# Routed expert steps of one transformer block: for 128-token steps the tokens become the stationary operand, gate and up stream as 256 columns, and the result is transposed back

## The chip, the cores and the metric

The kernel runs on one core of one Trainium2 chip. The metric is the device time of one launch in microseconds (us). The core has five instruction queues that run side by side and meet only at semaphores: TensorE (PE, matmuls, with a separate row PEld for its weight loads), VectorE (DVE), ScalarE (ACT), GpSimd (POOL) and SyncE (SP). Each takes its instructions strictly in the order in which the program lists them.

## What is computed

One block on x of shape 4 x 256 x 256: a modulation from c, a masked attention with 16 heads, and then an expert layer on its 1,024 tokens. The change is in the expert layer:

```
scores = sigmoid(tokens @ w_router.T)             # 1024 x 8
topk_w, topk_i = top_k(scores, 2)                 # two experts for each token
topk_w = topk_w / sum(topk_w)
gate = silu(einsum('th,eih->tei', xt, wg))        # h = 256, i = 640
up   = einsum('th,eih->tei', xt, wu)
expert_out = einsum('tei,ehi->teh', gate * up, wd)
out = einsum('te,teh->th', comb, expert_out)      # + two shared experts for all tokens
```

All is float32. The kernel writes each operand as a high part (fp32r) and a low part, the rest, and each product as three matmuls: high by high, high by low, low by high.

## The kernel before, in words

The kernel first does modulation, attention and the two shared experts (until about 242 us of the span), and sorts the 2,048 (token, expert) pairs into slots. Then come 15 **steps**, each with the tokens of one expert alone: 8 wide steps of 256 tokens (odd = 0) and 7 single steps of 128 tokens (odd = 1), in the order wide, single, wide, and so on, the last one wide. The steps k = 0 to 14 run in a hardware loop of wide and single in turn; here W stands for a wide step, S for the single step behind it, and W' for the next wide step. A number behind the letter is one of the IT = 5 tiles of 128 hidden units.

For each tile the work is this chain:

- gate-up (PE, `step_gate_up`, L1014): before, the stationary operand is 128 x 128 of the gate or up weights and the tokens stream. Two parts (gate, up) x two halves of the 256 channels x three products = 12 matmuls, of 256 columns in a wide step, of 128 in a single one. The result has hidden units on the partitions, tokens along the row.
- silu (ACT, L1226) of the gate into `r_f`, one of a ring of two.
- mul (DVE, L1604): `r_f` times the up part in PSUM.
- high (ACT, L1230): `r_hi` from `r_f`. low (DVE, L1631): `r_lo` = `r_f` - `r_hi`.
- down (PE, `step_down`, L1027): `r_hi` and `r_lo` are stationary, the 256 columns of the down weights stream; three products for each 128 tokens, so 6 matmuls wide and 3 single. It waits for the tile's low (`s_ral`, L1029).

Beside these the weights of the tiles to come are split: w_hi (ACT, L1228, one tile of 128 x 768) and w_lo (DVE, L1612). There is one buffer for each tile number, so the split for a tile of the next step comes after this step's down of it: PE runs gate-up LEAD = 3 tiles ahead of down, and ACT issues one split for each gate-up that has ended, behind its silu; DVE follows. Within a step, the split behind silu i is for tile i + 2 of the same step where i < 3, and for tile i - 3 of the next step where i is 3 or 4. Gate-up waits for its tile's w_lo (`s_wlo`, L1018).

The order that each queue is given within a step, for i = 0 to 4:

- PE: the transposes of the next step's tokens (4 for a wide step, 2 for a single one, L970), then down i, gate-up i + 3 (of the next step where that is past 4).
- ACT: silu i, w_hi, high i; behind i = 2 also the tokens' high part (L1166).
- DVE: mul i, low i - 1 (the last low of the step before where i = 0), w_lo; behind i = 2 the tokens' low part (L1531), behind i = 3 `step_out` of the step before (L1625: scales the down results in PSUM into `y_out`, one instruction for 128 tokens). POOL adds `y_out` into DRAM by indirect DMA.

Of the kernel before, what the change touches and what calls it, by code (L numbers as in the profile page):

```python
# [7 lines left out]
P = 128  # L8
# [3 lines left out]
KC = C // P  # L12
GH = 4
G = H // GH
E, NSH, I = 8, 2, 640
IT = I // P
# [8 lines left out]
SW = 2 * P  # L25
PAIRS = TOPK * T // SW
SINGLES = E - 1
STEPS = PAIRS + SINGLES
# [21 lines left out]
def adaln_block_kernel(nc, x, c_t, wmod, wqk, bqk, low_rows, wv, bv, wo, bo, wr, experts, shared, out):  # L50
    fp32 = mybir.dt.float32
# [12 lines left out]
    with ctx:  # L64
# [3 lines left out]
        def sem(name):  # L68
            return ctx.enter_context(nc.semaphore(name))
# [262 lines left out]
        s_rau = sem("s_rau")  # L332
        s_rah = sem("s_rah")
        s_ral = sem("s_ral")
        s_rdn = sem("s_rdn")
        s_yo = sem("s_yo")
        s_shg = sem("s_shg")
# [429 lines left out]
        def _(pe):  # L767
# [246 lines left out]
            def step_gate_up(k, i, odd):  # L1014

                if i == 0:
                    pe.wait_ge(s_xtl, k + 1)
                pe.wait_ge(s_wlo, (k + NSH) * IT + i + 1)  # L1018
                for part in range(2):
                    pairs = []  # L1020
                    for c in range(KC):
                        w = slice((part * KC + c) * P, (part * KC + c + 1) * P)
                        pairs += three(w_hi[:, i, w], w_lo[:, i, w], xt_hi[odd][:, c, 0:WIDE[odd]], xt_lo[odd][:, c, 0:WIDE[odd]])
                    last = products(pe, ps[:, i, part * SW:part * SW + WIDE[odd]], pairs)
                last.then_inc(s_rgu, 1)

            def step_down(k, i, odd):  # L1027

                pe.wait_ge(s_ral, k * IT + i + 1)  # L1029
                if i == 0:  # L1030
                    pe.wait_ge(s_yo, k + 1)
                d = slice(2 * KC * P, WC)
                for t in range(WIDE[odd] // P):
                    a = slice(t * P, (t + 1) * P)
                    last = products(pe, ps[:, 5 + odd, t * C:(t + 1) * C],
                                    three(r_hi[:, i, a], r_lo[:, i, a], w_hi[:, i, d], w_lo[:, i, d]),
                                    start=i == 0 and t == 0, stop=i == IT - 1, skip=True)
                last.then_inc(s_rdn, 1)

            def step_products(k, odd, last=False):  # L1040

                for i in range(IT):
                    step_down(k, i, odd)
                    if i + LEAD < IT:
                        step_gate_up(k, i + LEAD, odd)
                    elif not last:
                        step_gate_up(k + 1, i + LEAD - IT, 1 - odd)


            for i in range(LEAD):  # L1050
                if i == 1:
                    down(NSH * UE - 1)
                step_gate_up(0, i, 0)

            pe.wait_ge(s_sh, 2)
            with pe.Fori(0, STEPS // 2) as pair:
                for odd in range(2):
                    k = pair * 2 + odd

                    step_tokens(k + 1, 1 - odd, 7)  # L1060
                    step_products(k, odd)
            step_products(STEPS - 1, 0, last=True)

        @block.scalar
        def _(act):
# [147 lines left out]
            def step_hidden(k, odd, first=False, last=False):  # L1213
                for i in range(IT):
                    ring = (odd + i) % 2


                    step_k, tile = (k, i + IT - LEAD) if i < LEAD else (k + 1, i - LEAD)
                    split = not (first and tile < LEAD and i < LEAD) and (i < LEAD or not last)
                    if i == (1 if first else 0) or i == LEAD and not last:  # L1220
                        eid = act.value_load(step_i[0:1, ds(step_k, 1)], min_val=0, max_val=E - 1)

                    act.wait_ge(s_rgu, k * IT + i + 1)
                    if not first or i >= 2:
                        act.wait_ge(s_ral, k * IT + i - 1)
                    act.activation(r_f[:, ring, 0:WIDE[odd]], ps[:, i, 0:WIDE[odd]], ACT.Silu).then_inc(s_rsilu, 1)  # L1226
                    if split:
                        act.activation(w_hi[:, tile, :], next_weights(2, eid, tile), ACT.Copy).then_inc(s_wh, 1)  # L1228
                    act.wait_ge(s_rau, k * IT + i + 1)
                    act.activation(r_hi[:, i, 0:WIDE[odd]], r_f[:, ring, 0:WIDE[odd]], ACT.Copy).then_inc(s_rah, 1)  # L1230
                    if i == 2 and not last:
                        step_tokens_high(k + 1, 1 - odd, 7)

            step_hidden(0, 0, first=True)
            with act.Fori(0, STEPS // 2 - 1) as pair:
                for odd in (1, 0):
                    step_hidden(pair * 2 + (2 - odd), odd)
            step_hidden(STEPS - 2, 1)
            step_hidden(STEPS - 1, 0, last=True)
        @block.vector  # L1240
        def _(dve):
            dve.sem_inc(s_at, 1)
# [353 lines left out]
            def step_hidden(k, odd, pair=None, first=False, last=False):  # L1596
                for i in range(IT):
                    ring = (odd + i) % 2
                    step_k, tile = (k, i + IT - LEAD) if i < LEAD else (k + 1, i - LEAD)
                    split = not (first and tile < LEAD and i < LEAD) and (i < LEAD or not last)  # L1600
                    if i == (1 if first else 0) or i == LEAD and not last:
                        eid = dve.value_load(step_i[0:1, ds(step_k, 1)], min_val=0, max_val=E - 1)
                    dve.wait_ge(s_rsilu, k * IT + i + 1)
                    dve.tensor_tensor(r_f[:, ring, 0:WIDE[odd]], r_f[:, ring, 0:WIDE[odd]], ps[:, i, SW:SW + WIDE[odd]],  # L1604
                                      ALU.mult).then_inc(s_rau, 1)
                    if i >= 1:
                        hidden_low(k, odd, i - 1)
                    elif not first:
                        hidden_low(k - 1, 1 - odd, IT - 1)
                    if split:  # L1610
                        dve.wait_ge(s_wh, (step_k + NSH) * IT + tile + 1)
                        dve.tensor_tensor(w_lo[:, tile, :], next_weights(2, eid, tile), w_hi[:, tile, :].bitcast(fp32),  # L1612
                                          ALU.subtract).then_inc(s_wlo, 1)
                    if i == 2 and not last:
                        step_tokens_low(k + 1, 1 - odd, 7)
                    if i == 3 and not first:
                        step_out(pair, 1 - odd)

            def step_out(pair, odd):
                dve.wait_ge(s_rdn, (pair * 2 + odd + 1) * IT)  # L1620
# [8 lines left out]
            def hidden_low(k, odd, i):  # L1629
                dve.wait_ge(s_rah, k * IT + i + 1)  # L1630
                dve.tensor_tensor(r_lo[:, i, 0:WIDE[odd]], r_f[:, (odd + i) % 2, 0:WIDE[odd]],  # L1631
                                  r_hi[:, i, 0:WIDE[odd]].bitcast(fp32), ALU.subtract).then_inc(s_ral, 1)

            step_hidden(0, 0, first=True)
            dve.wait_ge(s_of, 16)
            with dve.Fori(0, STEPS // 2 - 1) as pair:
                for odd in (1, 0):
                    step_hidden(pair * 2 + (2 - odd), odd, pair)
            step_hidden(STEPS - 2, 1, SINGLES - 1)
            step_hidden(STEPS - 1, 0, SINGLES - 1, last=True)  # L1640
            hidden_low(STEPS - 1, 0, IT - 1)
            step_out(PAIRS - 1, 0)


# [51 lines left out]
```

## Time and profile before

| what | value |
|---|---|
| median of 3 runs | 417.37 us (415.19 to 419.41) |
| the profiled execution | 417.6 us |
| its span, first to last instruction | 415.9 us |
| around the span | 1.7 us |
| busy: PE, DVE, ACT, POOL | 88%, 69%, 55%, 27% of the span |
| mean granted TensorE clock | 0.958 of 2.4 GHz |

The profile is of one execution. Busy shares are of the whole span, which holds stages with different limits. A matmul's duration in a row is from its own start until its result is out; matmuls overlap, so what one costs in a stream is the distance between starts.

### The profile page before, as it was taken

The numbers are of one execution on the slowest core, as the hardware profiler recorded it, in microseconds if no ns is written. First come the engines' busy times: TensorE is split into PE (matmuls) and PEld (weight loads), VectorE is DVE, ScalarE is ACT, GpSimd is POOL, SyncE is SP. The second block draws the span as 40 slices with busy tenths as digits, with TensorE's granted clock in tenths as the row PEclk, the third lists the DMA queues.
The fourth block names the chain that finished last, engine by engine and source line by source line (L and its number), as shares of the span: only waits on it lengthen the run. The fifth ranks groups of instructions, "written<-read, shape, count | busy, mean of one in ns | idle before, by whom it ended". The sixth has DMA issues, their size and how long they took to land.

```text
span 415.9 us, 8156 instructions
## 1 busy us (share of the span) xinstructions
PE 364.6 (88%) x2744; PEld 318.7 (77%) x2744; DVE 286.1 (69%) x643; ACT 227.4 (55%) x520; POOL 110.5 (27%) x124
## 2 busy tenths in 40 slices
PE   2654899999989699999899989999999999999940
PEld 2652477686867588888688789999999999999940
DVE  4723686879798854256962486888888888888820
ACT  1505376857779523464222556767676767676610
POOL 5303023400000100000076341434343434343433
PEclk9995899999999899999989999999999999999995
DMA  7457587754940099975072418232322233232262
GB/s 270 172 172 235 175 294 261 211 140 135 272 143 2 0 359 334 418 275 233 0 259 85 84 47 119 47 68 49 64 48 65 49 65 49 64 48 65 33 146 25
DMA packets 36353, 58.03 MB, mean 140 GB/s; under 512 B 6516, under 2 KB 32372, under 8 KB 34904
## 3 DMA queue, kind: packets, MB, share of 16 engines
q1 hardware_dynamic: 27112, 44.02, 31.3%
q0 software_dynamic: 6832, 11.33, 14.3%
q10 hardware_dynamic: 2384, 2.36, 1.9%
q8 instruction: 14, 0.23, 0.2%
q14 instruction: 11, 0.09, 0.1%
HBM read 41.87 MB, written 16.87 MB: 141 GB/s over the span
## 4 chain that ended last, share of the span: by engine, by line
PE 56%; DVE 17%; DMA 7%; ACT 6%; POOL 6%; issue 5%; ACTq 1%; POOLq 0%; DVEq 0%
PE ps L674 43%; POOL slots_x L582 4%; PE ps L842 3%; DVE nmax L1316 2%; PE ps L824 2%; PE ps L829 2%; PE ps L858 2%; ACT w_hi L1228 2%; DVE w_lo L1612 2%; DMA wmod_first<-in_wmod 2%; POOL acc L600 2%; DMA slots_x<-x_all,slot_i 2%; DVE p_t L1323 1%; DMA st_k<-k_dram 1%; PE ps L970 1%
## 5 line engine op out<-in xcount | busy, mean ns | idle before, releaser
L1612 DVE TENSOR_TENSOR w_lo<-w_raw,w_hi 128x768 fp32r<-128x768 f32 x72 | 68.9, 957 | 10.8 <-ACT w_hi L1228 7.6
L600 POOL DMA_INDIRECT acc<-y_out,of_slot x23 | 36.7, 1595 | 93.6 <-DVE y_out L1625 91.1
L1228 ACT ACTIVATE w_hi<-w_raw 128x768 fp32r x72 | 60.3, 837 | 0.0
L1226 ACT ACTIVATE r_f<-ps 128x256 f32<-128x256 f32 (+1 forms) x75 | 25.0, 334 | 47.2 <-PE ps L674 44.7
L674 PE MATMUL ps<-xt_hi,w_hi 128*128 128x256 f32 x160 | 47.6, 297 | 0.7
L674 PE MATMUL ps<-xt_hi,w_lo 128*128 128x256 f32 x160 | 45.3, 283 | 0.0
L674 PE MATMUL ps<-xt_lo,w_hi 128*128 128x256 f32 x160 | 45.2, 283 | 0.0
L1097 ACT ACTIVATE p_sb<-ps,nmax 128x256 f32<-128x256 f32 (+1 forms) x128 | 43.5, 440 | 0.4 <-DVE nmax L1316 0.4
L674 PE MATMUL ps<-xt_lo_odd,w_hi 128*128 128x128 f32 x140 | 38.6, 275 | 0.0
L674 PE MATMUL ps<-xt_hi_odd,w_lo 128*128 128x128 f32 x140 | 38.5, 275 | 0.0
L1316 DVE TENSOR_REDUCE nmax<-ps 128x2 f32<-128x256 f32 x64 | 32.5, 548 | 8.3 <-PE ps L829 8.0
L1604 DVE TENSOR_TENSOR r_f<-r_f,ps 128x256 f32<-128x256 f32 (+1 forms) x75 | 26.7, 356 | 15.1 <-ACT r_f L1226 14.9
L674 PE MATMUL ps<-w_hi,r_hi 128*128 128x256 f32 x115 | 35.3, 307 | 2.0 <-DVE r_lo L1631 1.8
L674 PE MATMUL ps<-xt_hi_odd,w_hi 128*128 128x128 f32 x140 | 36.7, 262 | 0.2 <-DVE w_lo L1612 0.2
L1548 DVE TENSOR_TENSOR act_f<-act_f,ps 128x512 f32<-128x512 f32 x20 | 13.7, 686 | 30.3 <-ACT act_f L1176 30.3
L674 PEld LDWEIGHTS ps<-xt_hi,w_hi 128*128 128x128 f32 x160 | 30.5, 191 | 5.0 <-DVE w_lo L1612 4.7
L674 PE MATMUL ps<-h_hi,w_hi 128*128 128x512 f32 x80 | 32.7, 408 | 0.0
L1176 ACT ACTIVATE act_f<-ps 128x512 f32<-128x512 f32 x20 | 11.9, 596 | 37.6 <-PE ps L674 37.4
L674 PE MATMUL ps<-w_lo,r_hi 128*128 128x256 f32 x115 | 32.5, 282 | 0.0
L674 PE MATMUL ps<-w_hi,r_lo 128*128 128x256 f32 x115 | 32.4, 282 | 0.0
L674 PE MATMUL ps<-h_lo,w_hi 128*128 128x512 f32 x80 | 32.1, 401 | 0.0
L674 PE MATMUL ps<-h_hi,w_lo 128*128 128x512 f32 x80 | 31.9, 398 | 0.0
(248 smaller groups left out, 1009.2 us busy)
## 6 DMA issues: line engine op xcount, KB each, us to landing
w_raw<-in_experts SPq DMA_DIRECT2D x8, 1920.0 KB, 12.4
st_q<-q_dram SPq DMA_DIRECT2D x32, 128.0 KB, 3.2
w_raw<-in_shared SPq DMA_DIRECT2D x2, 1920.0 KB, 9.8
st_k<-k_dram SPq DMA_DIRECT2D x24, 128.0 KB, 3.2
slots_x<-zeros SPq DMA_DIRECT2D x8, 260.0 KB, 4.5
xg<-slots_x SPq DMA_DIRECT2D x8, 256.0 KB, 3.0
k_dram<-c_hik SPq DMA_DIRECT2D x12, 128.0 KB
x_all<-in_x SPq DMA_DIRECT2D x4, 256.0 KB, 4.6
```

The costliest lines, as they stand in the source:

```text
L582: pool.indirect_dma_start(slots_x[:, :], bass.IndirectOffsetOnAxis(ap=slot_i[j][:, n:n + 1], axis=0), x_all[:, n, :], None).then_inc(s_sca ...
L600: pool.indirect_dma_start(acc[:, :], bass.IndirectOffsetOnAxis(ap=of_slot[:, block, AT_TOKEN - C:AT_TOKEN - C + 1].bitcast(i32), axis=0), ...
L674: last = pe.matmul(dst, a, m, start=start and j == 0, stop=stop and j == len(pairs) - 1, skip_group_check=skip)
L842: last = pe.transpose(ps[:, 4 + j // 3, (j % 3) * P:(j % 3 + 1) * P], p_sb[:, U % SR, j * P:(j + 1) * P], ident[:, :])
L1097: last = act.activation(p_sb[:, U % SR, o:o + (qt + 1) * P], ps[:, 2 * (U % 2) + i, QK[qt]:QK[qt] + (qt + 1) * P], ACT.Exp, bias=nmax[:, U ...
L1176: act.activation(act_f[:, u % 2, :], ps[:, u % 2, :], ACT.Silu).then_inc(s_silu, 1)
L1226: act.activation(r_f[:, ring, 0:WIDE[odd]], ps[:, i, 0:WIDE[odd]], ACT.Silu).then_inc(s_rsilu, 1)
L1228: act.activation(w_hi[:, tile, :], next_weights(2, eid, tile), ACT.Copy).then_inc(s_wh, 1)
L1316: last = dve.tensor_reduce(nmax[:, U % MR, 2 * qt:2 * qt + 2], ps[:, 2 * (U % 2):2 * (U % 2) + 2, QK[qt]:QK[qt] + (qt + 1) * P], AX.X, ALU ...
L1548: dve.tensor_tensor(act_f[:, u % 2, :], act_f[:, u % 2, :], ps[:, 2 + u % 2, :], ALU.mult).then_inc(s_au, 1)
L1604: dve.tensor_tensor(r_f[:, ring, 0:WIDE[odd]], r_f[:, ring, 0:WIDE[odd]], ps[:, i, SW:SW + WIDE[odd]], ALU.mult).then_inc(s_rau, 1)
L1612: dve.tensor_tensor(w_lo[:, tile, :], next_weights(2, eid, tile), w_hi[:, tile, :].bitcast(fp32), ALU.subtract).then_inc(s_wlo, 1)
```

## The change

Wide steps keep their products. For a single step:

- gate-up has the 128 tokens stationary (`xt_hi[1]`, `xt_lo[1]`), and gate and up of one tile stream together as one operand of 2 x 128 columns: two halves of the channels x three products = 6 matmuls of 256 columns. The result has tokens on the partitions: gate in columns 0 to 127, up in 128 to 255 of the tile's bank.
- silu and mul are as before, on this layout. Then PE transposes `r_f` back into columns 256 to 383 of the bank (`single_back`, one matmul of 128 columns, waits for mul by `s_rau`, and reports on `s_rtr`).
- high reads the transposed result from PSUM; low reads it from PSUM too.
- The order moves: high i and low i are issued two tiles later than silu i (at i + 2, `single_high(pair, i - 2)` on ACT behind silu, `single_low(pair, i - 2)` on DVE behind mul and ahead of w_lo); those of tile 3 stand behind the step's last split, those of tile 4 in the next wide step's tile 0. PE has `single_back` 0 ahead of the tokens' transposes and `single_back` i + 1 ahead of down i.
- silu i of a single step now waits for the back-transpose of tile i - 2, where it waited for low i - 2. The loops are written out as wide and single bodies.

The core of the diff (added lines; the removed functions are those printed above; eight leading spaces are cut):

```diff
@@ -1011,18 +1012,33 @@
             step_tokens(0, 0, 0)
         if u >= 1 and u + 1 not in (LG_AT, RK_AT):
             down(u - 1)
+    def wide_gate_up(pair, i):
         if i == 0:
+            pe.wait_ge(s_xtl, pair * 2 + 1)
+        pe.wait_ge(s_wlo, (pair * 2 + NSH) * IT + i + 1)
         for part in range(2):
             pairs = []
             for c in range(KC):
                 w = slice((part * KC + c) * P, (part * KC + c + 1) * P)
+                pairs += three(w_hi[:, i, w], w_lo[:, i, w], xt_hi[0][:, c, :], xt_lo[0][:, c, :])
+            last = products(pe, ps[:, i, part * SW:(part + 1) * SW], pairs)
         last.then_inc(s_rgu, 1)
+    def single_gate_up(pair, i):
+        if i == 0:
+            pe.wait_ge(s_xtl, pair * 2 + 2)
+        pe.wait_ge(s_wlo, (pair * 2 + 1 + NSH) * IT + i + 1)
+        pairs = []
+        for c in range(KC):
+            hi, lo = (part[:, i, 0:2 * KC * P].rearrange("p (g c w) -> p g c w", g=2, c=KC)[:, :, c, :] for part in (w_hi, w_lo))
+            pairs += three(xt_hi[1][:, c, 0:P], xt_lo[1][:, c, 0:P], hi, lo)
+        products(pe, ps[:, i, 0:2 * P], pairs).then_inc(s_rgu, 1)
+    def single_back(pair, i):
+        pe.wait_ge(s_rau, (pair * 2 + 1) * IT + i + 1)
+        pe.transpose(ps[:, i, SW:SW + P], r_f[:, (1 + i) % 2, 0:P], ident[:, :]).then_inc(s_rtr, 1)
...
     with pe.Fori(0, STEPS // 2) as pair:
+        step_tokens(pair * 2 + 1, 1, 7)
+        for i in range(IT):
+            step_down(pair * 2, i, 0)
+            if i + LEAD < IT:
+                wide_gate_up(pair, i + LEAD)
+            else:
+                single_gate_up(pair, i + LEAD - IT)
+        single_back(pair, 0)
+        step_tokens(pair * 2 + 2, 0, 7)
+        for i in range(IT):
+            if i + 1 < IT:
+                single_back(pair, i + 1)
+            step_down(pair * 2 + 1, i, 1)
+            if i + LEAD < IT:
+                single_gate_up(pair, i + LEAD)
+            else:
+                wide_gate_up(pair + 1, i + LEAD - IT)
+    for i in range(IT):
+        step_down(STEPS - 1, i, 0)
+        if i + LEAD < IT:
+            wide_gate_up(PAIRS - 1, i + LEAD)
...
+    def split_high(eid, tile):
+        act.activation(w_hi[:, tile, :], next_weights(2, eid, tile), ACT.Copy).then_inc(s_wh, 1)
+    def wide_hidden(pair, first=False, last=False):
         for i in range(IT):
             if i == (1 if first else 0) or i == LEAD and not last:
+                eid = act.value_load(step_i[0:1, ds(pair * 2 + i // LEAD, 1)], min_val=0, max_val=E - 1)
+            act.wait_ge(s_rgu, pair * 2 * IT + i + 1)
+            if i >= 2:
+                act.wait_ge(s_ral, pair * 2 * IT + i - 1)
+            elif not first:
+                act.wait_ge(s_rtr, pair * IT + i - 1)
+            act.activation(r_f[:, i % 2, :], ps[:, i, 0:SW], ACT.Silu).then_inc(s_rsilu, 1)
+            if i == 0 and not first:
+                single_high(pair - 1, IT - 1)
+            if i >= LEAD and not last:
+                split_high(eid, i - LEAD)
+            if i < LEAD and not (first and i == 0):
+                split_high(eid, i + IT - LEAD)
+            act.wait_ge(s_rau, pair * 2 * IT + i + 1)
+            act.activation(r_hi[:, i, :], r_f[:, i % 2, :], ACT.Copy).then_inc(s_rah, 1)
             if i == 2 and not last:
+                step_tokens_high(pair * 2 + 1, 1, 7)
+    def single_high(pair, i):
+        act.wait_ge(s_rtr, pair * IT + i + 1)
+        act.activation(r_hi[:, i, 0:P], ps[:, i, SW:SW + P], ACT.Copy).then_inc(s_rah, 1)
+    def single_hidden(pair):
+        for i in range(IT):
+            if i in (0, LEAD):
+                eid = act.value_load(step_i[0:1, ds(pair * 2 + 1 + i // LEAD, 1)], min_val=0, max_val=E - 1)
+            act.wait_ge(s_rgu, (pair * 2 + 1) * IT + i + 1)
+            if i >= 2:
+                act.wait_ge(s_rtr, pair * IT + i - 1)
+            else:
+                act.wait_ge(s_ral, pair * 2 * IT + i + IT - 1)
+            act.activation(r_f[:, (1 + i) % 2, 0:P], ps[:, i, 0:P], ACT.Silu).then_inc(s_rsilu, 1)
+            if i >= 2:
+                single_high(pair, i - 2)
+            split_high(eid, (i + IT - LEAD) % IT)
+            if i == 2:
+                step_tokens_high(pair * 2 + 2, 0, 7)
+        single_high(pair, IT - 2)
+    wide_hidden(0, first=True)
     with act.Fori(0, STEPS // 2 - 1) as pair:
...
+    def split_next(k, eid, tile):
+        dve.wait_ge(s_wh, (k + NSH) * IT + tile + 1)
+        dve.tensor_tensor(w_lo[:, tile, :], next_weights(2, eid, tile), w_hi[:, tile, :].bitcast(fp32),
+                          ALU.subtract).then_inc(s_wlo, 1)
+    def wide_hidden(pair, first=False, last=False):
         for i in range(IT):
             if i == (1 if first else 0) or i == LEAD and not last:
...
+                eid = dve.value_load(step_i[0:1, ds(pair * 2 + i // LEAD, 1)], min_val=0, max_val=E - 1)
+            dve.wait_ge(s_rsilu, pair * 2 * IT + i + 1)
+            dve.tensor_tensor(r_f[:, i % 2, :], r_f[:, i % 2, :], ps[:, i, SW:2 * SW], ALU.mult).then_inc(s_rau, 1)
+            if i >= 1:
+                wide_low(pair, i - 1)
+            elif not first:
+                single_low(pair - 1, IT - 1)
+            if i >= LEAD and not last:
+                split_next(pair * 2 + 1, eid, i - LEAD)
+            if i < LEAD and not (first and i == 0):
+                split_next(pair * 2, eid, i + IT - LEAD)
+            if i == 2 and not last:
+                step_tokens_low(pair * 2 + 1, 1, 7)
+            if i == 3 and not first:
+                step_out(pair - 1, 1)
+    def single_hidden(pair):
+        for i in range(IT):
+            if i in (0, LEAD):
+                eid = dve.value_load(step_i[0:1, ds(pair * 2 + 1 + i // LEAD, 1)], min_val=0, max_val=E - 1)
+            dve.wait_ge(s_rsilu, (pair * 2 + 1) * IT + i + 1)
+            dve.tensor_tensor(r_f[:, (1 + i) % 2, 0:P], r_f[:, (1 + i) % 2, 0:P], ps[:, i, P:2 * P],
                               ALU.mult).then_inc(s_rau, 1)
+            if i == 0:
+                wide_low(pair, IT - 1)
+            if i >= 2:
+                single_low(pair, i - 2)
+            split_next(pair * 2 + 1 + i // LEAD, eid, (i + IT - LEAD) % IT)
+            if i == 2:
+                step_tokens_low(pair * 2 + 2, 0, 7)
+            if i == 3:
+                step_out(pair, 0)
...
+    def wide_low(pair, i):
+        dve.wait_ge(s_rah, pair * 2 * IT + i + 1)
+        dve.tensor_tensor(r_lo[:, i, :], r_f[:, i % 2, :], r_hi[:, i, :].bitcast(fp32), ALU.subtract).then_inc(s_ral, 1)
+    def single_low(pair, i):
+        dve.wait_ge(s_rah, (pair * 2 + 1) * IT + i + 1)
+        dve.tensor_tensor(r_lo[:, i, 0:P], ps[:, i, SW:SW + P], r_hi[:, i, 0:P].bitcast(fp32), ALU.subtract).then_inc(s_ral, 1)
+    wide_hidden(0, first=True)
     dve.wait_ge(s_of, 16)
```

## Rows read from the trace of the kernel before

**Rows 1.** Busy time by window, one period of a wide and a single step.
```profile
core 0: us, PE busy (x) PEld busy (x) DVE busy (x) ACT busy (x) POOL busy (x), PEclk, DMA share, GB/s
...
300.30:321.08 20.78, 20.68 (x173) 20.08 (x172) 17.63 (x36) 14.03 (x32) 7.97 (x6) 1.00 0.30 57
```

**Rows 2.** Who waited for whom, 300.3 to 321.08: total us, times, longest.
```profile
ACT r_f L1226 <- PE ps L674: 6.3, 10, 0.9
...
DVE w_lo L1612 <- ACT w_hi L1228: 1.4, 5, 0.4
...
PEld ps L674 <- DVE w_lo L1612: 0.7, 3, 0.3
```

**Rows 3.** Timeline of PE, single step to wide step: start, duration, line, tiles.
```profile
302.25 0.34 PE L674 MATMUL ps<-w_hi,r_hi 128*128 128x256 f32 x1
...
304.61 0.39 PE L674 MATMUL ps<-xt_hi,w_hi 128*128 128x256 f32 x1
304.83 0.28 PE L674 MATMUL ps<-xt_lo,w_hi 128*128 128x256 f32 x1
...
306.15 0.28 PE L674 MATMUL ps<-w_hi,r_hi 128*128 128x256 f32 x1
...
310.26 0.38 PE L970 MATMUL ps<-ident,xg 128*128 128x128 f32 x2
...
315.68 0.27 PE L674 MATMUL ps<-xt_hi_odd,w_lo 128*128 128x128 f32 x1
...
316.68 0.28 PE L674 MATMUL ps<-xt_hi_odd,w_lo 128*128 128x128 f32 x1
```

**Rows 4.** Timeline of ACT in the same period.
```profile
301.24 0.30 ACT L1230 ACTIVATE r_hi<-r_f 128x128 fp32r<-128x128 f32 x1
301.44 0.59 ACT L1166 ACTIVATE xt_hi<-ps 128x512 fp32r<-128x512 f32 x1
302.44 0.28 ACT L1226 ACTIVATE r_f<-ps 128x128 f32<-128x128 f32 x1 [0.41 <-PE ps L674]
302.62 0.84 ACT L1228 ACTIVATE w_hi<-w_raw 128x768 fp32r x1
303.35 0.30 ACT L1230 ACTIVATE r_hi<-r_f 128x128 fp32r<-128x128 f32 x1
...
310.46 0.38 ACT L1226 ACTIVATE r_f<-ps 128x256 f32<-128x256 f32 x1 [0.63 <-PE ps L674]
310.74 0.84 ACT L1228 ACTIVATE w_hi<-w_raw 128x768 fp32r x1
```

**Rows 5.** Timeline of DVE in the same period.
```profile
302.36 0.68 DVE L1531 TENSOR_TENSOR xt_lo<-ps,xt_hi 128x512 fp32r<-128x512 f32 x1
302.96 0.28 DVE L1604 TENSOR_TENSOR r_f<-r_f,ps 128x128 f32<-128x128 f32 x1
303.16 0.28 DVE L1631 TENSOR_TENSOR r_lo<-r_f,r_hi 128x128 fp32r<-128x128 f32 x1
303.60 0.96 DVE L1612 TENSOR_TENSOR w_lo<-w_raw,w_hi 128x768 fp32r<-128x768 f32 x1 [0.15 <-ACT w_hi L1228]
304.47 0.87 DVE L1625 SCALAR_TENSOR_TENSOR y_out<-ps,of_slot,gate_rows 128x256 f32<-128x256 f32 x2
305.26 0.28 DVE L1604 TENSOR_TENSOR r_f<-r_f,ps 128x128 f32<-128x128 f32 x1
...
310.87 0.42 DVE L1604 TENSOR_TENSOR r_f<-r_f,ps 128x256 f32<-128x256 f32 x1 [0.25 <-ACT r_f L1226]
311.21 0.42 DVE L1631 TENSOR_TENSOR r_lo<-r_f,r_hi 128x256 fp32r<-128x256 f32 x1
```

**Rows 6.** Busy and clock by window around a PE wait in the shared stage.
```profile
204.00:205.00 1.00, 0.00 (x0) 0.00 (x0) 1.00 (x3) 0.79 (x2) 0.00 (x0) 1.00 0.00 0
205.00:206.00 1.00, 0.30 (x2) 0.30 (x3) 0.93 (x5) 0.32 (x1) 0.00 (x0) 1.00 0.00 0
...
208.00:210.00 2.00, 2.00 (x6) 1.56 (x5) 1.99 (x4) 0.63 (x1) 1.21 (x1) 0.50 0.01 4
```

More of the change, by code:

```diff
@@ L334, in adaln_block_kernel @@
         s_ral = sem("s_ral")
+        s_rtr = sem("s_rtr")
         s_rdn = sem("s_rdn")
@@ L1022, in step_gate_up @@
                         w = slice((part * KC + c) * P, (part * KC + c + 1) * P)
-                        pairs += three(w_hi[:, i, w], w_lo[:, i, w], xt_hi[odd][:, c, 0:WIDE[odd]], xt_lo[odd][:, c, 0:WIDE[odd]])
-                    last = products(pe, ps[:, i, part * SW:part * SW + WIDE[odd]], pairs)
+                        pairs += three(w_hi[:, i, w], w_lo[:, i, w], xt_hi[0][:, c, :], xt_lo[0][:, c, :])
+                    last = products(pe, ps[:, i, part * SW:(part + 1) * SW], pairs)
                 last.then_inc(s_rgu, 1)
+            def single_gate_up(pair, i):
[10 more added lines that the diff above has]
+                pe.transpose(ps[:, i, SW:SW + P], r_f[:, (1 + i) % 2, 0:P], ident[:, :]).then_inc(s_rtr, 1)
             def step_down(k, i, odd):
@@ L1038, in step_down @@
                 last.then_inc(s_rdn, 1)
[L1040 to L1047, printed above, removed]
             for i in range(LEAD):
@@ L1052, in _ @@
                     down(NSH * UE - 1)
-                step_gate_up(0, i, 0)
+                wide_gate_up(0, i)
             pe.wait_ge(s_sh, 2)
             with pe.Fori(0, STEPS // 2) as pair:
[L1057 to L1062, printed above, removed]
+                step_tokens(pair * 2 + 1, 1, 7)
[19 more added lines that the diff above has]
+                    wide_gate_up(PAIRS - 1, i + LEAD)
         @block.scalar
@@ L1211, in _ @@
                            ACT.Copy).then_inc(s_sh, 1)
-            def step_hidden(k, odd, first=False, last=False):
+            def split_high(eid, tile):
+                act.activation(w_hi[:, tile, :], next_weights(2, eid, tile), ACT.Copy).then_inc(s_wh, 1)
+            def wide_hidden(pair, first=False, last=False):
                 for i in range(IT):
-                    ring = (odd + i) % 2
-                    step_k, tile = (k, i + IT - LEAD) if i < LEAD else (k + 1, i - LEAD)
-                    split = not (first and tile < LEAD and i < LEAD) and (i < LEAD or not last)
@@ L1220, in step_hidden @@
                     if i == (1 if first else 0) or i == LEAD and not last:
[L1221 to L1228, printed above, removed]
@@ L1229, in step_hidden @@
-                    act.wait_ge(s_rau, k * IT + i + 1)
-                    act.activation(r_hi[:, i, 0:WIDE[odd]], r_f[:, ring, 0:WIDE[odd]], ACT.Copy).then_inc(s_rah, 1)
-                    if i == 2 and not last:
-                        step_tokens_high(k + 1, 1 - odd, 7)
-            step_hidden(0, 0, first=True)
+                        eid = act.value_load(step_i[0:1, ds(pair * 2 + i // LEAD, 1)], min_val=0, max_val=E - 1)
[4 more added lines that the diff above has]
+                        act.wait_ge(s_rtr, pair * IT + i - 1)
@@ L1235, in _ @@
+            wide_hidden(0, first=True)
             with act.Fori(0, STEPS // 2 - 1) as pair:
[L1236 to L1239, printed above, removed]
+                single_hidden(pair)
+                wide_hidden(pair + 1)
+            single_hidden(SINGLES - 1)
+            wide_hidden(PAIRS - 1, last=True)
         @block.vector
@@ L1594, in _ @@
             last.then_inc(s_sh, 1)
-            def step_hidden(k, odd, pair=None, first=False, last=False):
+            def split_next(k, eid, tile):
[3 more added lines that the diff above has]
+            def wide_hidden(pair, first=False, last=False):
                 for i in range(IT):
-                    ring = (odd + i) % 2
-                    step_k, tile = (k, i + IT - LEAD) if i < LEAD else (k + 1, i - LEAD)
-                    split = not (first and tile < LEAD and i < LEAD) and (i < LEAD or not last)
@@ L1601, in step_hidden @@
                     if i == (1 if first else 0) or i == LEAD and not last:
-                        eid = dve.value_load(step_i[0:1, ds(step_k, 1)], min_val=0, max_val=E - 1)
-                    dve.wait_ge(s_rsilu, k * IT + i + 1)
-                    dve.tensor_tensor(r_f[:, ring, 0:WIDE[odd]], r_f[:, ring, 0:WIDE[odd]], ps[:, i, SW:SW + WIDE[odd]],
-                                      ALU.mult).then_inc(s_rau, 1)
[L1606 to L1617, printed above, removed]
+                        eid = dve.value_load(step_i[0:1, ds(pair * 2 + i // LEAD, 1)], min_val=0, max_val=E - 1)
@@ L1627, in step_out @@
                 last.then_inc(s_yo, 1)
[L1629 to L1634, printed above, removed]
+            def wide_low(pair, i):
[5 more added lines that the diff above has]
+            wide_hidden(0, first=True)
             dve.wait_ge(s_of, 16)
             with dve.Fori(0, STEPS // 2 - 1) as pair:
[L1637 to L1641, printed above, removed]
+                single_hidden(pair)
+                wide_hidden(pair + 1)
+            single_hidden(SINGLES - 1)
+            wide_hidden(PAIRS - 1, last=True)
+            wide_low(PAIRS - 1, IT - 1)
             step_out(PAIRS - 1, 0)
```

4 lines of the change are left out of this document (1 added, 3 removed).

## The prediction

> **What bounds the kernel now.** I read the page's busy shares first, then the windows, the waits and the timelines of the routed stage, which is all that the change touches. A wide and a single step repeat every 20.78 us; seven such periods fit between 237.8 and 383.4 us. In one period PE is busy 20.68 of 20.78 us, DVE 17.63, ACT 14.03, at full clock [rows 1]. ACT's silu waits 6.3 us for PE, PE waits 0.7 us in all for w_lo, and never for a low [rows 2]. So PE is the bound, by a small margin: its waits sit at the seam to the wide step, where it has run out of queued work before DVE has split the weights.
>
> **Prices.** A matmul of 128 streamed columns costs 111 ns from start to start (9 between 315.68 and 316.68), one of 256 columns 120 ns (11 between 304.83 and 306.15): half the columns save almost nothing. A transpose costs 0.11 us (two are 0.38 us with the last one's 0.27 of latency). After a wait the first matmul takes 0.22 in place of 0.12 (304.61 to 304.83), so each stop costs 0.10 more [rows 3]. ACT, start to start: silu 0.18 single, 0.28 wide; w_hi 0.73; high 0.20 single [rows 4]. DVE: mul and low 0.20 single, 0.34 wide; w_lo 0.87; the wide tokens' low 0.60; `step_out` of a wide step 0.79 [rows 5]. Handoffs: silu starts 0.19 after the gate-up's last matmul has made room on PE (302.25 to 302.44), mul 0.03 after silu's end; w_lo starts 0.98 after w_hi (302.62 to 303.60), PE 1.01 after w_lo (303.60 to 304.61), and so I let a down start 0.05 after the low's 0.28 us are over, 0.33 after its start [rows 3 to 5].
>
> **What the change takes from PE.** Per single tile, 12 x 0.111 = 1.33 us of gate-up go and 6 x 0.120 = 0.72 come, plus 0.11 for the transpose back: 0.50 less, 2.5 us in a period of five such tiles. By work alone PE then has 105 + 30 = 135 matmuls of 256 columns (16.2 us) and 11 transposes (1.2 us): 17.4 us. DVE and ACT keep the same instructions on tiles of the same size; high and low now read PSUM, as silu and mul of that size do at the same 0.28 us [rows 4, 5], so I price that at nothing. It could cost up to 0.1 us each, 1 us a period, or gain none. The two-piece stream (gate and up lie 256 columns apart) shows in no row. No row suggests a gain below 0.11 us; I take the 0.12 of the 256-column row and keep, as an upper end, twice that.
>
> The Trainium skill (TensorE: Matmul & The Clock Gate, Back-to-back issue gap) gives about 81 ns per matmul in a stream of loads and 128-column matmuls. By it the sixty removed matmuls would be worth 4.9 us in a period, not 6.7, and PE's gain 1.8 us smaller. The trace has 111 ns and decides.
>
> **What the change adds to the path.** The low of a single tile i used to stand at i + 1, one long gate-up earlier than PE asked for it. Now low i stands on DVE behind mul i + 2, and that needs silu i + 2, hence the end of gate-up i + 2. On PE, down i is the next thing behind that gate-up but for one back-transpose of 0.11 us (and four token transposes at i = 0). So PE ends a gate-up, and then sits through silu, mul and low of 0.19 + 0.31 + 0.20 + 0.33 = 1.03 us with 0.11 us of work. Behind the waiting down stand gate-up i + 3, and behind it the next silu and the next split: everything. Walk one period with these prices, 0 at the wide step's start on PE (tokens' transposes; silu W2 then starts at 0.19):
>
> PE does the two transposes and down W0 until 0.94, gate-up W3 until 2.38, down W1, gate-up W4 until 4.54, down W2, gate-up S0 until 5.98, down W3 until 6.70. Gate-up S1 needs its w_lo: silu W4 4.74, w_hi 5.02, w_lo 6.00, ready 7.01: **wait 0.31**. It ends at 7.83, down W4 at 8.55, gate-up S2 at 9.27 (its w_lo, at DVE 7.41, is in time).
>
> Back-transpose 0, four token transposes and back-transpose 1 take until 9.94. Silu S2 waits also for back-transpose 0, whose result is out 0.3 after its start, and starts at 9.58; DVE is in w_lo S3 until 10.06, mul then, low S0 10.26, ready 10.59: **wait 0.65**. Down S0 until 11.05, gate-up S3 until 11.77, back-transpose until 11.88. Silu 11.97; mul 12.41, behind w_lo and the tokens' low; low S1 12.61, ready 12.94: **wait 1.06**. Down S1 until 13.40, gate-up S4 until 14.12, transpose until 14.23. Silu 14.32; mul only at 14.99, behind w_lo of W'0 (13.33 to 14.20) and `step_out` (0.79); low S2 15.19, ready 15.52: **wait 1.29**. Down S2 until 15.98, gate-up W'0 until 17.42, transpose, down S3 until 17.89, gate-up W'1 until 19.33, down S4 until 19.69. Gate-up W'2 needs w_lo: silu 17.62, high S4 17.90, w_hi 18.10, w_lo 19.08, ready 20.09: **wait 0.40**. It ends at 21.63, and the next period starts.
>
> Waits 3.7 us, five restarts 0.5, work 17.4: 21.6 us for 20.78, so +0.85 us a period. The seven periods make +6.0 us; the last wide step and the tail behind it are the same instructions. In the profiled execution that is 417.6 + 6.0 = 423.6 us, which stands 0.2 above the median of 417.37, no more than the runs scatter. The clock (below) can only add, so I say 424. Within 1%, about 4 us, counts as no change, the least that a measurement of this kernel can tell.
>
> **Rivals.**
>
> 1. The lows arrive in time and PE collects its gain (faster). Then what sets the period is the chain that each split hangs on, from one gate-up's end to the start of the second one behind it: silu, w_hi, w_lo, with a high ahead of w_hi in places. Through W2, W4, S1, S3 and W'0 five links at 0.19 + 0.28 (0.18 behind a single tile) + 0.98 + 1.01, about 2.4 us, and two highs of 0.20 are 12.5 us, the gate-ups themselves 5.8: 18.3 us, 18.8 with restarts. 7 x 2.0 = 14 us less, 404 us. Against it: no row has silu, mul and low done within 0.11 us of a gate-up's end. It decides for this rival if PE could run the gate-up behind the waiting down first. The Trainium skill (TensorE: Matmul & The Clock Gate, step-by-step part) says of PE's reorder window that only weight loads are pulled ahead and the matmuls stay in program order; by that rule this rival is out. The rows bear it out: gate-ups and downs alternate in the listed order [rows 3].
>
> 2. A wash. The same waits, each some 0.25 us shorter than I make them, because DVE and ACT hand over faster than the starts that I measured on busy engines. Five of them take 1.2 us off 21.6, and the kernel ends within 4 us of where it was, 415 to 421.
>
> 3. The clock falls. In the shared stage PE stood still through 204 to 205 us and most of 205 to 206, and from 207 to 210 us it had 1.2 GHz in place of 2.4 [rows 6]. The single step now has two stops of 1.1 and 1.3 us with only 1.3 us of work between them. Each such fall would put some 3 us of matmuls at half rate, of which about 1.5 us are lost. Twice in seven periods is +3 (427), every time +10 (434). It decides if the granted clock is under 1.00 in windows after 260 us.
>
> 4. The two-piece stream costs twice the price: 0.72 us more on each of 35 gate-ups is 25 us of PE, of which the waits for w_lo (0.7 us a period) and the cover of the splits take back some 5: 444.
>
> **How the numbers follow.** The walk as it is, 422 to 426: 0.50. The clock on top, 426 to 434: 0.16. The wash: 0.18. Faster, around 404, also any of the ground between: 0.12. The dear stream: 0.04. So faster by over 1% 0.12, within 1% 0.18, slower by over 1% 0.70. The range from 416 to 430 leaves out the first and last of these and half of the clock's.
>
> **What would show it.** After the change a period from one wide step's token transposes to the next is 21.6 us, PE busy in about 18 of it. The waits gain a line that was not there, PE or PEld for DVE `r_lo`, three in each single step, some 3 us in a period and 20 in all, the longest at tile 2 behind `step_out`. PE's wait for w_lo stays near 0.7 us a period. The matmuls `w_hi` by `xt_hi_odd` are 128x256 and 0.12 us apart. I am wrong if the period is under 20.6, if the waits for `r_lo` are under 1.5 us in a period, or if the clock's tenths fall.

## The result, and the profile after the change

The changed kernel takes 429.28 us (median of 4 runs, 425.47 to 430.82) where the kernel before took 416.82 (4 runs, 415.19 to 419.41): 1.027 times as long, 95% interval 1.023 to 1.031. The forecast was 424 with a range of 416 to 430, on the right side and too small. The profiled execution took 428.8 us with a span of 427.1, 11.2 us more than before. One of the three signs that I had named for being wrong came true: the clock's tenths fall in one of the periods read (0.93 in the second row below).

PE got less to do, as intended: 354.2 us busy for 364.6. One period of a wide and a single step, from one wide step's two token transposes to the next, by window (columns as in [rows 1]; the first an undisturbed period, the second the sixth):

```profile
core 0: us, PE busy (x) PEld busy (x) DVE busy (x) ACT busy (x) POOL busy (x), PEclk, DMA share, GB/s
315.52:337.57 22.05, 19.20 (x148) 17.71 (x147) 17.52 (x35) 13.77 (x32) 7.85 (x6) 1.00 0.30 55
359.66:383.04 23.38, 20.56 (x149) 19.08 (x147) 17.49 (x35) 13.77 (x32) 7.88 (x6) 0.93 0.27 51
```

The period was 20.78 us [rows 1] and is 22.05 to 22.16 where the clock stays at 1.00. DVE and ACT do the same work as before. PE has 148 matmuls for 173 and stands still for nearly 3 us. Who waited for whom in the first of these windows:

```profile
PEld ps L675 <- DVE r_lo L1700: 3.1, 3, 1.3
...
PE ps L675 <- DVE r_lo L1700: 2.4, 3, 1.0
...
DVE w_lo L1644 <- ACT w_hi L1235: 1.8, 5, 0.5
PEld ps L675 <- DVE w_lo L1644: 1.0, 3, 0.6
```

The first two lines are new against [rows 2]: three times in each single step PE waits for the low of a single tile (L1700). On the timeline of PE they are the downs S0, S1 and S2, and behind them a gate-up of the wide step that waits for its split (its low part, w_lo):

```profile
303.15 0.27 PE L1041 MATMUL ps<-ident,r_f 128*128 128x128 f32 x1
303.26 0.60 PE L971 MATMUL ps<-ident,xg 128*128 128x128 f32 x4
303.69 0.27 PE L1041 MATMUL ps<-ident,r_f 128*128 128x128 f32 x1
304.31 0.39 PE L675 MATMUL ps<-w_hi,r_hi 128*128 128x256 f32 x1 [0.34 <-DVE r_lo L1700]
...
306.78 0.39 PE L675 MATMUL ps<-w_hi,r_hi 128*128 128x256 f32 x1 [1.02 <-DVE r_lo L1700]
307.00 0.28 PE L675 MATMUL ps<-w_lo,r_hi 128*128 128x256 f32 x1
...
307.24 0.29 PE L675 MATMUL ps<-w_hi,xt_hi_odd 128*128 128x256 f32 x1
307.37 0.28 PE L675 MATMUL ps<-w_lo,xt_hi_odd 128*128 128x256 f32 x1
...
307.96 0.27 PE L1041 MATMUL ps<-ident,r_f 128*128 128x128 f32 x1
309.28 0.39 PE L675 MATMUL ps<-w_hi,r_hi 128*128 128x256 f32 x1 [1.05 <-DVE r_lo L1700]
...
311.18 0.27 PE L1041 MATMUL ps<-ident,r_f 128*128 128x128 f32 x1
...
313.99 0.38 PE L675 MATMUL ps<-xt_hi,w_hi 128*128 128x256 f32 x1 [0.39 <-DVE w_lo L1644]
```

The idle time in brackets counts from the modelled end of the matmul before, so the room on PE was about 0.15 us larger. The single gate-up is six matmuls of 256 columns from 307.24 to 307.96: 0.12 us each, as in [rows 3], although the streamed operand is in two pieces.

The 11.2 us of the profiled execution lie here. The two transposes of the first wide step start 0.96 us later than before (246.46 for 245.50), in stages that the change does not touch. Over the kernels of this document that start scatters by 4 us (244.39 to 248.52), so this part is no effect that can be counted on. From there to the two transposes of the seventh wide step it is 136.6 us for 127.1: 1.6 us more in the first period (24.81 for 23.19; it is the longest in both kernels), 1.3 to 1.4 in each of the next four, and 2.6 in the sixth, of which a fall of the clock has 1.3. What lies behind has the other 0.7.

### The profile page after: what moved, and what is told of

It is laid out like the page before. It is cut to its first block, busy times and chain, and to the rows that moved or that the text cites. A ratio compares the mean times of both kernels' runs of the same rounds, so it can differ in the third digit from the quotient of the medians.

```text
span 427.1 us, 7843 instructions
## 1 busy us (share of the span) xinstructions
PE 354.2 (83%) x2569; PEld 302.3 (71%) x2569; DVE 285.4 (67%) x643; ACT 225.7 (53%) x520; POOL 110.7 (26%) x124
## 4 chain that ended last, share of the span: by engine, by line
PE 51%; DVE 23%; ACT 9%; issue 7%; DMA 4%; ACTq 1%; POOL 1%; DVEq 1%; POOLq 0%
PE ps L675 39%; DVE w_lo L1644 4%; PE ps L843 3%; ACT w_hi L1235 3%; DVE nmax L1362 2%; DVE y_out L1690 2%; PE ps L825 2%; PE ps L830 2%; PE ps L859 2%; DVE r_lo L1696 2%; DMA wmod_first<-in_wmod 2%; DMA st_k<-k_dram 1%; DVE p_t L1369 1%; DMA k_dram<-c_hik 1%; DVE act_f L1594 1%
## 5 line engine op out<-in xcount | busy, mean ns | idle before, releaser
L675 PE MATMUL ps<-w_hi,r_hi 128*128 128x256 f32 x115 | 37.4, 325 | 19.6 <-DVE r_lo L1700 16.9
L675 PEld LDWEIGHTS ps<-w_hi,r_hi 128*128 128x128 f32 x115 | 21.9, 190 | 26.2 <-DVE r_lo L1700 21.8
L1246 ACT ACTIVATE r_f<-ps 128x256 f32<-128x256 f32 x40 | 15.4, 385 | 35.1 <-PE ps L675 21.9
L825 PE MATMUL ps<-mask_r,ident_r 128*128 128x384 f32 x64 | 19.7, 391 | 14.6 <-DMA st_k<-k_dram 12.0
L583 POOL DMA_INDIRECT slots_x<-x_all,slot_i x16 | 16.9, 1054 | 56.5 <-DVE r_c_high L1508 52.0
L675 PEld LDWEIGHTS ps<-xt_lo,w_hi 128*128 128x128 f32 x160 | 31.1, 195 | 0.0
```

The lines of the kernel that those rows point to most:

```text
L583: pool.indirect_dma_start(slots_x[:, :], bass.IndirectOffsetOnAxis(ap=slot_i[j][:, n:n + 1], axis=0), x_all[:, n, :], None).then_inc(s_sca ...
L825: pe.matmul(ps[:, 2 * (U % 2) + i, 0:3 * P], ident_r[:, :], mask_r[:, :], start=True, stop=False, skip_group_check=True)
L1246: act.activation(r_f[:, i % 2, :], ps[:, i, 0:SW], ACT.Silu).then_inc(s_rsilu, 1)
```

## The experiments

Each kernel is an edit of the changed kernel or of the one before; ratios are to the kernel before, measured on the same chip in the same rounds.

**One tile late in place of two.** On ACT and DVE high and low of tile i - 1 stand behind silu and mul i; PE transposes tile i back behind gate-up i + 1.

```diff
# ACT and DVE, single_hidden
-                    if i >= 2:
-                        single_high(pair, i - 2)
+                    if i >= 1:
+                        single_high(pair, i - 1)
...
-                        single_low(pair, i - 2)
+                        single_low(pair, i - 1)
# PE, behind a wide step's gate-ups of S1 and S2, and in the single step:
+                        if i + LEAD - IT >= 1:
+                            single_back(pair, i + LEAD - IT - 1)
...
-                        single_back(pair, i + 1)
+                    if i + LEAD <= IT:
+                        single_back(pair, i + LEAD - 1)
```

> The changed kernel with high and low of a single tile one tile behind its silu in place of two; PE's back-transpose of tile i moves up behind gate-up i + 1 for that. Nothing is left out. Theory (the late low holds PE): down i no longer needs silu and mul of the gate-up just ended, so the 3.1 us of waits for r_lo in each single step fall under 0.5 us, the period goes from 22.1 us to between 18.8 (the split chain) and 19.8 us, and the kernel to 405 to 411 us, below the kernel before. Rival (in the new layout ACT and DVE are simply too late, with the transpose in their chain, whatever the order): the waits move to w_lo or to the transposes and the period stays over 21 us, 420 us or more.

Measured: 411.25 us (6 runs), ratio 0.988 (0.985 to 0.990). One period by window, and the waits of PE in it:

```profile
308.05:327.99 19.94, 19.14 (x149) 17.85 (x148) 17.33 (x36) 13.72 (x32) 7.88 (x7) 1.00 0.33 59
```

```profile
PEld ps L675 <- DVE w_lo L1644: 1.8, 5, 0.5
...
PE ps L675 <- DVE w_lo L1644: 0.7, 3, 0.3
```

There is no line for a low any more. With the same layout and the same instructions, 18 us have gone from the kernel. So the order was what made the change slow, and the layout is a gain. The period is 0.1 us above the range and the total just past its end. The waits for w_lo went from 1.0 to 1.8 us: what PE waits for is now the splits.

**The old layout with the new order.** To see the order alone, the kernel before gets it: high and low of a single tile two tiles behind its silu, with a ring of three buffers of its own.

```diff
# ACT; DVE's mul and low alike
+                    if odd:
+                        if i == 0:
+                            act.wait_ge(s_acc, 16)
+                        if i >= 3:
+                            act.wait_ge(s_ral, k * IT + i - 2)
+                        act.activation(r_s[i % 3], ps[:, i, 0:P], ACT.Silu).then_inc(s_rsilu, 1)
+                        if i >= 2:
+                            late_high(k, i - 2)
```

> The kernel before, with its old layout, no back-transposes and its long single gate-ups, but with high and low of a single tile two tiles behind its silu, as in the changed kernel (the single tiles have a ring of three buffers of their own for it). Nothing is left out. Theory (the order alone costs): waits for r_lo of some 0.6, 1.0 and 1.1 us in each single step, 2.5 to 3 us, of which up to 0.8 replace waits for w_lo; period 22.5 to 23.3 us, kernel 430 to 435 us. Rival (the new layout or its transposes cost): the kernel stays within 3 us of 417.

Measured: 461.01 us (4 runs), ratio 1.106 (1.102 to 1.111), well above both. The period by window:

```profile
306.12:331.49 25.37, 23.16 (x174) 22.59 (x172) 17.29 (x35) 13.91 (x32) 7.92 (x6) 0.87 0.26 47
```

The rival is out: the order slows the old layout even more than the new one. But 4.6 us in a period are more than waits can explain, and the clock column has 0.87. The total says less than the period, since the first period is this experiment's own. It takes 36.9 us, some 11 more than the later ones: the ring's memory waits for a DMA (`s_acc`), PE stands still for 5.2 us until 259.95, and the granted clock is 0.50 from 258 to 276 us.

**The same with PE kept busy.** Extra matmuls on small bf16 tiles, whose results are not used, stand ahead of the downs that wait.

```diff
+                    if odd and i == 0:
+                        pe.wait_ge(s_yo, k + 1)
+                    if odd:
+                        for _ in range((4, 7, 7, 0, 0)[i]):
+                            pe.matmul(ps[:, 6, SW:SW + P], ones[:, :], upper[:, :], start=False, stop=True, skip_group_check=True)
                     step_down(k, i, odd)
```

Ahead of the first of them PE also waits until `step_out` is done with that bank (`s_yo`); in the trace no wait of PE there ends with it. The kernel of the next filled experiment has the same line.

> The kernel before with the lows of single tiles two tiles late (as in the run of that order above, with its 5 us stop in front of the first single step, which comes from where its ring lies), and 18 extra small matmuls on PE where it waits for them. Theory (the late lows cost 3 us a period by themselves, and the fall of the clock that they bring 1.6 us more): the clock stays at 1.00, and the period goes from 25.4 to 23.8 us, the kernel from 461 to 447 us. Rival (the late order costs all 4.6 us a period itself): 25 us or more.

Measured: 447.01 us (4 runs), ratio 1.068 (1.061 to 1.075).

```profile
306.46:329.90 23.44, 21.89 (x192) 21.15 (x191) 17.78 (x35) 13.91 (x32) 8.74 (x6) 1.00 0.29 50
```

14 us less by doing more, nearly all of it behind the first period, which has the stop and the low clock in this kernel too (35.9 us, mean clock 0.71). In the five periods from 283.0 to 400.3 us the granted clock is 1.00. The late lows by themselves cost 23.44 - 20.78 = 2.7 us a period; the lower clock that they brought cost the other 1.9. (0.87 over 25.4 us is about twice the half-rate time of the changed kernel's sixth period, 0.93 over 23.4 us. The other periods of the unfilled kernel behind the first show 0.81 to 0.93, and take 24.8 to 27.0 us.)

**Where the walk was short: the loop's turn.** Set beside the walk of the prediction, the stretch from the four token transposes to the two of the next wide step takes 12.26 us for the 12.25 walked. The other stretch, from the two to the four, takes 9.84 us for 9.38. Its trace on ACT and DVE shows a silu S0 0.76 us behind gate-up S0's room on PE (321.48), and everything behind it:

```profile
321.25 0.41 ACT L1254 ACTIVATE r_hi<-r_f 128x256 fp32r<-128x256 f32 x1
322.24 0.28 ACT L1271 ACTIVATE r_f<-ps 128x128 f32<-128x128 f32 x1 [0.57 <-PE ps L675]
```

```profile
321.50 0.96 DVE L1644 TENSOR_TENSOR w_lo<-w_raw,w_hi 128x768 fp32r<-128x768 f32 x1
322.74 0.29 DVE L1671 TENSOR_TENSOR r_f<-r_f,ps 128x128 f32<-128x128 f32 x1 [0.28 <-ACT r_f L1271]
322.94 0.42 DVE L1696 TENSOR_TENSOR r_lo<-r_f,r_hi 128x256 fp32r<-128x256 f32 x1
323.42 0.96 DVE L1644 TENSOR_TENSOR w_lo<-w_raw,w_hi 128x768 fp32r<-128x768 f32 x1
```

Here the loops of both queues jump back. The next two kernels move the jump by one step, on ACT alone and on both:

```diff
-            with act.Fori(0, STEPS // 2 - 1) as pair:
-                single_hidden(pair)
-                wide_hidden(pair + 1)
-            single_hidden(SINGLES - 1)
+            single_hidden(0)
+            with act.Fori(0, STEPS // 2 - 1) as pair:
+                wide_hidden(pair + 1)
+                single_hidden(pair + 1)
```

> The changed kernel with only ACT's loop turned by one step; DVE's loop stays. Theory (it is ACT's own turn that makes silu S0 late): silu S0 starts 0.2 to 0.3 us after gate-up S0 has ended in place of 0.76, and undisturbed periods are 21.75 us, as with both loops turned. Rival (DVE's turn has a part in it): 21.9 to 22.1 us.

> The changed kernel with the loops of ACT and DVE turned by one step: the first single step stands ahead of the loop, and the loop holds a wide and then a single step, so that the loop's end falls on the seam from single to wide, where ACT waits 1.9 us for PE anyway. The same instructions otherwise. Theory (silu S0 is 0.56 us late because ACT's queue turns its loop there, and that holds w_lo of S2 and gate-up S2): the period falls by 0.4 to 0.5 us from 22.1 us, the kernel by 3 us. Rival (silu S0 is late for another reason, the load of the expert's number or a semaphore): no change, within 1 us.

Measured: ACT alone 429.67 us (4 runs, 1.027, 1.020 to 1.034), both 428.72 (6 runs, 1.031, 1.028 to 1.034): neither is faster than the changed kernel, so the 3 us forecast for both did not show in the time. The periods did change. With ACT alone turned, silu S0 comes 0.33 us behind gate-up S0, but mul S0 behind a hole of DVE's own, whose releaser is "issue":

```profile
325.52 0.29 DVE L1671 TENSOR_TENSOR r_f<-r_f,ps 128x128 f32<-128x128 f32 x1 [0.28 <-issue]
```

```profile
296.31:318.30 21.99, 19.13 (x148) 17.71 (x147) 17.46 (x35) 13.78 (x32) 7.80 (x6) 1.00 0.29 54
```

With both turned, silu S0 is 0.33 us behind too, mul S0 follows w_lo without a hole, and the undisturbed period is 21.75 us. The forecast for ACT alone missed: one queue's turn gives 0.1 us, both give 0.3 (0.4 to 0.5 were forecast). The load of the expert's number, which stands at the head of the single step, stands there in both kernels, so it is not what made silu S0 late. In two successive periods of the kernel with both turned:

```profile
290.93:313.90 22.97, 20.29 (x148) 19.13 (x147) 17.15 (x35) 13.77 (x32) 7.81 (x6) 0.93 0.30 52
313.90:335.65 21.75, 18.80 (x148) 17.64 (x147) 17.61 (x36) 13.77 (x32) 7.78 (x6) 1.00 0.30 54
```

In the four periods from 290.9 to 380.6 us, every other one has a fall of the clock (22.97 and 23.20 us beside 21.75 and 21.77). All six periods together take 136.0 us for the changed kernel's 136.6: what the turn won, a second fall took back.

**The clock in the new layout.** The kernel with both loops turned, and extra matmuls (4, 8 and 8) ahead of downs S0 to S2.

```diff
+                    if i == 0:
+                        pe.wait_ge(s_yo, pair * 2 + 2)
+                    for _ in range((4, 8, 8, 0, 0)[i]):
+                        pe.matmul(ps[:, 6, SW:SW + P], ones[:, :], upper[:, :], start=False, stop=True, skip_group_check=True)
                     step_down(pair * 2 + 1, i, 1)
```

> The changed kernel with turned loops, and with 20 extra small matmuls on PE in each single step, 4, 8 and 8 ahead of down S0, S1 and S2, where PE waits for a low; their results go to a spare part of a PSUM bank and are not used. Theory (in those waits the clock falls in some of the periods, 1.2 to 1.5 us each, and the extra matmuls stand where PE would stand still): the granted clock stays at 1.00 through the routed stage, every period is 21.75 us, the runs of one kernel differ by less than 2 us, and the time is 423 to 425 us, some 4 us under the turned loops alone, although PE does more. Rival (the long periods come from elsewhere): periods over 23 us stay, 428 us or more.

Measured: 424.88 us (6 runs, 423.58 to 426.20), ratio 1.018 (1.015 to 1.021), 3.8 us under the same kernel without them.

```profile
292.04:313.81 21.77, 19.90 (x169) 18.89 (x167) 17.35 (x35) 13.79 (x32) 7.80 (x6) 1.00 0.30 54
313.81:335.56 21.75, 19.92 (x168) 18.90 (x167) 17.33 (x35) 13.77 (x32) 7.77 (x6) 1.00 0.31 55
```

The granted clock stays at 1.00, and every period behind the first (24.4 us) is 21.8 us. The runs still differ by 2.6 us, where I had forecast less than 2. A trace without a fall proves little by itself, as the next experiment's trace has none either and no filling; it is the six runs of each kernel, and the filled old layout, that show it. In the changed kernel itself the fall of the sixth period reads so:

```profile
372.00:375.00 3.00, 1.45 (x10) 1.22 (x10) 2.65 (x7) 1.70 (x6) 0.00 (x0) 1.00 0.00 1
375.00:378.00 3.00, 2.48 (x11) 2.49 (x12) 1.62 (x5) 0.82 (x2) 2.35 (x2) 0.53 0.18 14
```

PE was busy for half of 372 to 375 us, in the single step's two long waits, and had half its clock right behind them, where the wide gate-ups stand. Over the four runs of the changed kernel, mean clocks of 0.950, 0.950, 0.955 and 0.959 go with 430.82, 429.75, 428.82 and 425.47 us. That fits, but it does not count the falls: the mean is over the whole span, and the one-tile order, with none in its periods, has 0.956 in its profiled run.

**A term of the third wait.** The wide step's `step_out` on DVE goes from behind split 3 to the end of the single step.

```diff
-                    if i == 3:
-                        step_out(pair, 0)
                 single_low(pair, IT - 2)
+                step_out(pair, 0)
```

> The changed kernel with the wide step's step_out on DVE moved from behind split 3 to the very end of the single step, behind low S3. The same instructions otherwise. Theory (mul S4 and low S2 stand behind the 0.79 us of step_out, and down S2 behind them): the third wait for r_lo falls from 1.2 to 0.9 us, the period by 0.2 to 0.4 us, the kernel by 1.5 to 3 us. Rival (silu, mul and low hold it by themselves): the same within 1 us, or longer by what step_out delays behind it.

Measured: 428.35 us (5 runs), ratio 1.028 (1.026 to 1.031), against the changed kernel's 1.027: no difference in the time. The undisturbed period is 21.86 us, 0.2 less, and the waits for r_lo fell from 3.1 to 2.9 us. The third wait fell from 1.2 to 1.0 us, where 0.9 had been forecast. Its trace has no fall of the clock, and its six periods take 133.7 us for 136.6; but it starts the first of them 1.2 us later, and takes 0.7 us more behind the last, where its chain goes through the gate rows, as in the last experiment below. The term is real but small, and seven times 0.2 us are within the scatter of the start and of the clock.

**The best of the parts.** One tile late, and both loops turned.

```diff
# the edits of the first experiment, and on ACT and DVE:
+            single_hidden(0)
...
+                wide_hidden(pair + 1)
+                single_hidden(pair + 1)
```

> The one-tile order and the turned loops together. The same instructions as in the changed kernel. Theory (two separate costs: the late low, and ACT's loop turn ahead of silu S0): the period goes from 19.94 us (one-tile order) down by another 0.3 to 0.5, the kernel from 411 to 408 us. Rival (with the lows early DVE's own work holds the single step, and the turn hides behind it): the same 411 us within 1.

Measured: 408.53 us (5 runs, 407.60 to 409.00), ratio 0.978 (0.975 to 0.981): faster than the kernel before and the changed one.

```profile
306.44:326.01 19.57, 19.01 (x149) 17.83 (x147) 17.26 (x36) 13.77 (x32) 7.81 (x7) 1.00 0.33 60
```

**The same with the wide step's step_out moved to the end of the single step.**

```diff
# the edits of the kernel above, and on DVE:
-                    if i == 3:
-                        step_out(pair, 0)
+                step_out(pair, 0)
```

> As before with the wide step's step_out moved to the end of the single step on DVE. Nothing is left out. Theory (step_out stands ahead of w_lo of W'1, which PE waits for): 0.2 us a period, 1 to 2 us less than the one-tile order with turned loops. Rival (DVE is behind by work, not by order): no change.

Measured: 411.04 us (6 runs), ratio 0.984 (0.981 to 0.987): 2.5 us slower, which no theory had. The period is the same:

```profile
306.88:326.42 19.54, 18.87 (x148) 17.74 (x147) 17.28 (x36) 13.77 (x32) 9.18 (x7) 1.00 0.33 60
```

What differs is the end. The chain that ended last goes through POOL there (times of this kernel):

```profile
385.63 2.95 DMA gate_rows<-rows_dram,of_slot
388.58 1.09 issue
389.68 0.49 DVE y_out L1688
390.17 0.27 issue
390.44 4.44 DMA acc<-y_out,of_slot
```

The last wide step's result waits for gate rows that POOL gathers only after it has added the late `y_out`. With `step_out` early that chain was hidden, and `y_out` followed low directly. Between the two profiled executions 2.1 us lie: 0.4 of them ahead of the first wide step, none in the six periods together, and 1.7 behind the last of them. So where an order is free inside the loop it need not be free in the last turn. That this chain accounts for all of the 1.7 us is not shown.

## Why the prediction was right and where it was short

- **PE's gain, 2.5 us a period in work.** Right: 25 matmuls fewer, 0.12 us for each of 256 columns in two pieces, and with the lows in time the period falls below the old one (19.94, 19.57 us). The rival of a dear two-piece stream is out. High and low from PSUM, priced at nothing, kept their lengths (0.27 and 0.28 us).
- **The late low holds PE.** Right in place, kind and size. Walked 0.65, 1.06 and 1.29 us; measured from PE's room 0.5, 1.2 and 1.2. Taking the lateness out turned 1.027 into 0.988 and a period of 22.05 us into 19.94. Putting it into the old layout cost 2.7 us a period at full clock. The waits for w_lo, forecast near 0.7 us, were 1.0.
- **The period of 21.63 us.** Measured 22.05 to 22.16. The walk took silu S0 at the usual 0.19 us behind its gate-up. It left out the loop's turn on ACT and DVE at that place. Before the change a gate-up of 1.33 us hid it on ACT (silu S0 started at 317.07, 0.27 us behind its gate-up); behind one of 0.72 it is bare. That is 0.3 us by experiment, some 2 us in all; the rest of 0.1 is the walk's own error, open as to where.
- **The clock.** A rival at 0.16 with 1.5 us for a fall; it belonged into the forecast, which put it at nothing, and its sign, tenths that fall, came true. In the trace it fell in one of the six periods read, at 1.3 us; how often in the other runs is not shown.
- **The sum.** The profiled execution took 11.2 us more, and the walk gives 6.0. By the rows the missing 5.2 are about 2.1 for the turn (seven times 0.3), 1.3 for the clock, 0.7 for the walk's own error (seven times 0.1), and 1.0 by which the stage started later, which is scatter. So part of the distance between 424 and 429.28 has nothing to do with the change, and that 429.28 still lies inside a range that ends at 430 is in part luck.
- **The faster rival at 404.** It did not come, since PE did not run past the waiting down: in the trace the down and the gate-up behind it keep the listed order. The Trainium skill (TensorE: Matmul & The Clock Gate, step-by-step part) says that matmuls stay in program order; the trace agrees at each of the 21 waits. Where the experiments made the lows timely and turned the loops, the kernel came to 408.5 with a period of 19.6, 0.8 above the chain that I had added up. DVE is busy 17.3 of these 19.6 us, and its other work stands ahead of w_lo in places; that this makes up the 0.8 us is not shown.
- **The wash.** Out: the handoffs measured on busy engines held for waiting ones within 0.1 us.

## What to carry to other kernels

Halving an engine's work on a stretch also halves the cover of everything that was hidden behind it: before reordering, list for each wait how much of the engine's own queue lies between the event and the waiter, and redo the list with the shorter instructions. In a software pipeline, delaying a small producer by one more stage can cost more than the change saves: here 2.1 us a period. Read the clock column beside a period before explaining its length: a run of short waits can cost a second time.

## What the runs showed of the hardware

- Behind the two long waits of a single step (1.2 us each, with 1.2 us of work between) TensorE's granted clock fell to 1.2 GHz in one of six periods of the changed kernel, in two of six with both loops turned, and in none of six with `step_out` late. In the old layout with late lows it was under 1.00 in each of the five periods behind the first (0.81 to 0.93). Extra matmuls of no use in these waits kept it at 2.4 GHz and took 3.8 us (new layout) and 14 us (old) off the kernel.
- The turn of a hardware loop leaves a hole of about 0.4 to 0.6 us in a queue that has no other wait there, on ACT between a high and the next silu (321.66 to 322.24) and on DVE between w_lo and mul (0.37 us later than back to back, at 325.52).
- A matmul of 256 columns whose operand is two pieces of 128, 256 columns apart, costs 0.12 us, as one in a single piece.
